# Attended rows of edgeless nodes: made in the neighbour-sum stage instead of the first normalisation

**Profile.** The page is one execution under the profiler, slowest core; times in us unless marked ns, Lnnn a source line. Parts: engine busy times, 40 slices in busy tenths (PEclk is TensorE's granted clock), DMA queues, the critical chain, the costliest instruction groups (busy, mean ns, idle before and its releaser), DMA issues. The chain is left out here.

```text
span 5583.9 us, 89887 instructions
## 1 busy us (share of the span) xinstructions
PE 3607.1 (65%) x16972; PEld 2264.6 (41%) x16972; DVE 3910.5 (70%) x15140; ACT 2967.4 (53%) x8824; POOL 2891.5 (52%) x2795
## 2 busy tenths in 40 slices
PE   6687533999997869999966577766300005347674
PEld 5523201999995434444444455444200001114342
DVE  7799765999997981222266577778578877848763
ACT  8825301555554545455477555555366655559752
POOL 0027676666664553222100467647777745367467
PEclk9999855999999999999999899988755555569987
DMA  8802111000004863333389888876322224232122
GB/s 283 274 21 49 40 50 40 31 30 31 30 31 122 198 158 91 90 92 92 94 304 312 264 272 281 285 229 190 124 77 75 75 70 137 91 117 68 46 83 67
DMA packets 511240, 700.18 MB, mean 125 GB/s; under 512 B 127093, under 2 KB 286325, under 8 KB 511065
## 3 DMA queue, kind: packets, MB, share of 16 engines
q1 hardware_dynamic: 420120, 552.71, 31.8%
q0 software_dynamic: 90944, 145.77, 9.3%
HBM read 385.67 MB, written 326.86 MB: 128 GB/s over the span
## 5 line engine op out<-in xcount | busy, mean ns | idle before, releaser
L1412 POOL DMA_INDIRECT edge_from_rows<-normed_stream,edge_twice x196 | 207.9, 1061 | 487.6 <-DVE edge_twice L1687 377.3
L1381 ACT ACTIVATE mlp_g<-mlp_psG,mlp_b 128x512 f32<-128x512 f32 x392 | 269.3, 687 | 332.0 <-PE mlp_psG L1357 331.6
L1396 DVE SCALAR_TENSOR_TENSOR mlp_u<-mlp_psU,mlp_b,mlp_t 128x512 f32<-128x512 f32 x98 | 73.5, 750 | 531.1 <-PE mlp_psU L1363 531.1
L1412 POOL DMA_INDIRECT mlp_attr_rows<-in_edge_attr,dst_edge x196 | 195.2, 996 | 458.0 <-DMA attr_sorted<-mlp_attr_rows 418.9
L1028 POOL DMA_INDIRECT attend_hs<-normed,attend_gidx x196 | 279.2, 1425 | 215.2 <-ACT attend_gidx L1110 182.1
L1176 PE MATMUL attend_psM<-ident,attend_prod 128*128 128x128 f32 x3136 | 382.3, 275 | 0.8 <-DVE attend_prod L1098 0.8
L1176 PEld LDWEIGHTS attend_psM<-ident,attend_prod 128*128 128x128 f32 x3136 | 375.1, 192 | 3.6 <-DVE attend_prod L1098 1.4
L2511 PE MATMUL fold_psF<-dst_through,ones 128*128 128x1 f32 x2 | 0.6, 347 | 571.0 <-PEq L140 571.0
L1357 PE MATMUL mlp_psG<-mlp_t,mlp_w 128*128 128x512 f32 x784 | 354.1, 594 | 12.8 <-ACT mlp_t L1375 12.8
L1363 PE MATMUL mlp_psU<-mlp_g,mlp_w 128*128 128x512 f32 x784 | 352.3, 592 | 0.0
L1419 POOL DMA_INDIRECT out<-fold_y,dst_last x196 | 194.1, 991 | 224.6 <-ACT fold_y L2479 174.4
(11 more groups left out here) (586 smaller groups left out, 12518.0 us busy)
## 6 DMA issues: line engine op xcount, KB each, us to landing
normed_stream<-norm_xh SPq DMA_DIRECT2D x98, 512.0 KB, 3.0
edge_xh<-normed_stream SPq DMA_DIRECT2D x196, 256.0 KB
norm_xin<-in_x SPq DMA_DIRECT2D x194, 256.0 KB, 3.4
normed<-norm_h SPq DMA_DIRECT2D x98, 256.0 KB, 3.2
attended<-norm_y SPq DMA_DIRECT2D x98, 256.0 KB, 3.3
moments_y<-attended SPq DMA_DIRECT2D x98, 256.0 KB
mlp_out<-moments_turned SPq DMA_DIRECT2D x98, 256.0 KB
mlp_y<-mlp_out SPq DMA_DIRECT2D x98, 256.0 KB
```

What stands on the lines that cost most here:

```text
L1381: nc.scalar.activation(g[:, u % 2, m, :], psG[m][:], ACT.Gelu, bias=b1[:, m:m + 1]).then_inc(G_sb, 1)
L1396: nc.vector.scalar_tensor_tensor(u_sb[:, u, :], psU[u % 2][:], b2[:], t[:, u, :], ALU.add, ALU.add).then_inc(U_sb, 1)
L1412: pool.indirect_dma_start(out=dst, out_offset=None, in_=table, in_offset=bass.IndirectOffsetOnAxis(ap=idx, axis=0), bounds_check=bound, oo ...
```

**Starting point.**

| quantity | value |
|---|---|
| median of 3 runs | 5590.42 us (5584.15 to 5598.61) |
| time of the profiled execution | 5585.61 us |
| span of the profiled execution | 5583.9 us |
| busy TensorE / VectorE / ScalarE / GpSimd | 3607.1 / 3910.5 / 2967.4 / 2891.5 us |
| moved by DMA | 700.18 MB, 125 GB/s in the mean |
| mean granted TensorE clock | 0.846 of full speed |

**Task.**

```python
def reference(x, src, dst, ...):
    edge_index = jnp.stack([src, dst])
    h = jnp.maximum(_layernorm(x, axis=-1), 0.0)
    x = x + _L0_gnn_ref(h, wq, bq, wk, bk, wv, bv, wo, bo, ..., edge_index, ...)
    ...

def _L0_gnn_ref(...):            # x here is h: 50,000 rows of 128
    A, B = edge_index            # 25,000 edges
    q = (x @ wq + bq).reshape(n, H, D)        # 8 heads of 16
    k = (x @ wk + bk).reshape(n, H, D)
    v = (x @ wv + bv).reshape(n, H, D)
    score = jnp.einsum('ehd,egd->ehg', q[A], k[B])
    ssum = jax.ops.segment_sum(score, A, num_segments=n)
    cnt = jax.ops.segment_sum(jnp.ones((A.shape[0],)), A, num_segments=n)
    score = ssum / jnp.maximum(cnt, 1.0)[:, None, None]
    score = jax.nn.softmax(score, axis=-1)
    out = jnp.einsum('ehg,egd->ehd', score, v).reshape(n, EMB)
    out = out @ wo + bo
    x = _batchnorm(out + x, g1, be1)
    ...
```

**Patch.** The turning, the product and the store of the attended rows leave the first normalisation. The preparation of the matrix and its bias goes to the stage of shared rows, whose result is kept in three new buffers (`HeadMix`). The neighbour sum loads every chunk of `normed` again, turns it on TensorE between the counting products, copies it out of PSUM on ScalarE (it was VectorE before), multiplies it by the matrix, copies the product out on ScalarE and stores it. In the first normalisation VectorE's and ScalarE's lists of phases lose their copies.

```diff
@@ -722,42 +722,21 @@
         sp.dma_start(dst, rows(x, c)).then_inc(sem, 16)
 
 
-def first_norm(nc, k, s, x, wv, bv, wo, bo, H, Y):
+def first_norm(nc, k, s, x, H):
 
 
     with Stage(nc, "norm0") as st:
         norm = Norm(nc, st, k)
         xin = st.sb("xin", [P, R, J, D])
         h = st.sb("h", [P, R, J, D])
-        hT = st.sb("hT", [P, R, CH])
-        y = st.sb("y", [P, R, J, D])
-        wv_sb, wo_sb, mean = st.sb("wv", [P, D]), st.sb("wo", [P, D]), st.sb("mean", [P, D])
-        wvT, wmean, wc = st.sb("wvT", [P, D]), st.sb("wmean", [P, D]), st.sb("wc", [P, D])
-        bv_sb, bv_cols, bo_sb = st.sb("bv", [P, 1]), st.sb("bv_cols", [P, P]), st.sb("bo", [P, D])
-        bias, rest, parts = st.sb("bias", [P, D]), st.sb("rest", [P, D]), st.sb("parts", [P, 2, D], BF16)
-        bias16, ones16 = st.sb("bias16", [P, J, D], BF16), st.sb("ones16", [P, P], BF16)
-        headi = st.sb("headi", [P, D], I32)
-        psT = [st.ps(f"psT{i}", [P, CH]) for i in range(2)]
-        psY = [st.ps(f"psY{i}", [P, CH]) for i in range(2)]
-        psW = st.ps("psW", [P, 4, P])
-        weights, prep, mixed, used = st.sem("weights"), st.sem("prep"), st.sem("mixed"), st.sem("used")
...
-                    sp.dma_start(dst[:], src).then_inc(weights, 16)
-                sp.wait_ge(blank, 4)
-                for i in range(3):
-                    sp.dma_start(bo_sb[32 * i:32 * i + 1, :], row(bo)).then_inc(weights, 16)
-
                 def load(c, u):
                     after(sp, h_done, c - R + 1)
...
-
-                def store2(c, u):
-                    sp.wait_ge(y_sb, c + 1)
-                    sp.dma_start(rows(Y, c), y[:, u]).then_inc(ys[u], 16)
-                each_phases(sp, n, [load, (3, store), (6, store2)], R)
+                each_phases(sp, n, [load, (3, store)], R)
                 all_landed(sp, hs, n)
-                all_landed(sp, ys, n)
-
-            @block.gpsimd
-            def _(pool):
-                pool.memset(bo_sb[:], 0.0).then_inc(blank, 1)
-                pool.memset(bv_cols[:], 0.0).then_inc(blank, 1)
-                pool.memset(parts[:], 0.0).then_inc(blank, 1)
-                pool.memset(ones16[:], 1.0).then_inc(blank, 1)
-
-                pool.iota(headi[:], [[-1, D]], base=D, channel_multiplier=1).then_inc(prep, 1)
 
             @block.vector
...
                 def stats(c, u):
                     if isinstance(c, int) and c == n - 1:
                         dve.wait_ge(xl[u], 16 * (c // R + 2))
...
 
                 def coefs(c, u):
                     norm.dve_coefs(dve, c, u, lambda: after(dve, h_done, c - R + 1))
-
-                def take(c, u):
-                    dve.wait_ge(hT_ps, c + 1)
-                    after(dve, y_ps, c - R + 1)
-                    nc.vector.tensor_copy(hT[:, u, :], psT[u % 2][:]).then_inc(hT_sb, 1)
-                each_phases(dve, n, [(1, coefs), (0, stats), (3, take)], R)
+                each_phases(dve, n, [(2, coefs), (1, stats)], R)
 
             @block.scalar
             def _(act):
...
-                    after(act, hT_ps, c - R + 1)
                     norm.act_apply(act, h[:, u], xin[:, u], c, u).then_inc(h_done, 1)
-
-                def take(c, u):
-                    act.wait_ge(y_ps, c + 1)
-                    sent(act, ys, c, u)
-                    nc.scalar.copy(y[:, u].rearrange("p j d -> p (j d)"), psY[u % 2][:]).then_inc(y_sb, 1)
-                each_phases(act, n, [(1, apply), (0, root), (4, take)], R)
-
-            @block.tensor
-            def _(pe):
...
-                    pe.wait_ge(h_done, c + 1)
-                    after(pe, hT_sb, c - 1)
-                    for j in range(J):
-                        last = nc.tensor.transpose(psT[u % 2][:, j * P:(j + 1) * P], h[:, u, j, :], k.ident[:])
-                    last.then_inc(hT_ps, 1)
-
-                def mix(c, u):
-                    pe.wait_ge(hT_sb, c + 1)
-                    after(pe, y_sb, c - 1)
-                    rows_product(nc, psY[u % 2], hT[:, u], wc, ones16, bias16[:].rearrange("p j d -> p (j d)")).then_inc(y_ps, 1)
-                each_phases(pe, n, [turn, mix], R)
+                each_phases(act, n, [(2, apply), (1, root)], R)
 
...
-def sum_neighbours(nc, k, s, plan, H, edges, carry, hold, key, other, weight, rec):
+def sum_neighbours(nc, k, s, plan, H, Y, mix, edges, carry, hold, key, other, weight, rec):
...
-        n, quads = s.echunks, s.tiles // R
-        assert s.tiles % R == 0 and quads <= n
+        h, y = st.sb("h", [P, R, J, D]), st.sb("y", [P, R, J, D])
+        hT = st.sb("hT", [P, 2, CH])
+        psH = [st.ps(f"psH{i}", [P, CH]) for i in range(2)]
+        psY = [st.ps(f"psY{i}", [P, CH]) for i in range(2)]
+        hl, ys = ([st.sem(f"{v}{i}") for i in range(R)] for v in ("hl", "ys"))
+        H_ps, H_sb, Y_ps, Y_sb = (st.sem(v) for v in ("H_ps", "H_sb", "Y_ps", "Y_sb"))
+        n, quads, m = s.echunks, s.tiles // R, s.chunks
+        assert s.tiles % R == 0 and quads <= n and m * 2 == s.tiles
         with st.run() as block:
 
             @block.sync
             def _(sp):
                 counts.sp_load(sp)
+
+                def load(c, u):
+                    after(sp, H_ps, c - R + 1)
+                    sp.dma_start(h[:, u], rows(H, c)).then_inc(hl[u], 16)
+
+                def store(c, u):
+                    sp.wait_ge(Y_sb, c + 1)
+                    sp.dma_start(rows(Y, c), y[:, u]).then_inc(ys[u], 16)
+                each_phases(sp, m, [load, (4, store)], R)
                 counts.sp_end(sp)
+                all_landed(sp, ys, m)
+
+            @block.scalar
+            def _(act):
+                def take_turned(c, u):
+                    act.wait_ge(H_ps, c + 1)
+                    after(act, Y_ps, c - 1)
+                    nc.scalar.copy(hT[:, u % 2, :], psH[u % 2][:]).then_inc(H_sb, 1)
+
+                def take(c, u):
+                    act.wait_ge(Y_ps, c + 1)
+                    sent(act, ys, c, u)
+                    nc.scalar.copy(y[:, u].rearrange("p j d -> p (j d)"), psY[u % 2][:]).then_inc(Y_sb, 1)
+                each_phases(act, m, [(1, take_turned), (2, take)], R)
 
             @block.gpsimd
             def _(pool):
@@ -929,7 +866,23 @@
             @block.tensor
             def _(pe):
                 counts.pe_turn(pe)
-                each(pe, s.tiles, lambda t, u: counts.pe_count(pe, t, u), R)
+
+                def count(c, u):
+                    for q in range(2):
+                        counts.pe_count(pe, c * 2 + q, u % 2 * 2 + q)
+
+                def turn(c, u):
+                    landed(pe, hl, c, u)
+                    after(pe, H_sb, c - 1)
+                    for j in range(J):
+                        last = nc.tensor.transpose(psH[u % 2][:, j * P:(j + 1) * P], h[:, u, j, :], k.ident[:])
+                    last.then_inc(H_ps, 1)
+
+                def product(c, u):
+                    pe.wait_ge(H_sb, c + 1)
+                    after(pe, Y_sb, c - 1)
+                    rows_product(nc, psY[u % 2], hT[:, u % 2], mix.w, mix.ones, mix.bias[:].rearrange("p j d -> p (j d)")).then_inc(Y_ps, 1)
+                each_phases(pe, m, [(0, count), (1, turn), (2, product)], R)
                 counts.pe_starts(pe)
                 pe.wait_ge(add_chain, n * J)
                 nc.tensor.matmul(psC[:], plan.carry[:], edges[:, s.T * D:], start=True, stop=True).then_inc(carried, 1)
...
-def shared_rows(nc, k, L1, L3, shift_rows, still_rows):
+class HeadMix:
+
+
+    def __init__(self, stack, nc):
+        self.w = stack.enter_context(nc.sbuf_tensor("mix_w", [P, D], F32))
+        self.bias = stack.enter_context(nc.sbuf_tensor("mix_bias", [P, J, D], BF16))
+        self.ones = stack.enter_context(nc.sbuf_tensor("mix_ones", [P, P], BF16))
+
+
+def shared_rows(nc, k, L0, L1, L3, shift_rows, still_rows, mix):
...
+                for dst, src in ((wv_sb, L0["wv"][:, :]), (wo_sb, L0["wo"][:, :]), (bv_sb, column(L0["bv"]))):
+                    sp.dma_start(dst[:], src).then_inc(weights, 16)
+                sp.wait_ge(blank, 4)
+                for i in range(3):
+                    sp.dma_start(bo_sb[32 * i:32 * i + 1, :], row(L0["bo"])).then_inc(weights, 16)
                 sp.wait_ge(loaded, 64)
+
+            @block.gpsimd
+            def _(pool):
+                pool.memset(bo_sb[:], 0.0).then_inc(blank, 1)
+                pool.memset(bv_cols[:], 0.0).then_inc(blank, 1)
+                pool.memset(parts[:], 0.0).then_inc(blank, 1)
+                pool.memset(mix.ones[:], 1.0).then_inc(blank, 1)
+
+                pool.iota(headi[:], [[-1, D]], base=D, channel_multiplier=1).then_inc(prep, 1)
...
@@ -1452,6 +1435,28 @@
 
             @block.vector
             def _(dve):
+                dve.wait_ge(prep, 1)
...
+                nc.vector.tensor_tensor(mix.w[:], psW[:, 2, :], k.ident[:], ALU.add)
+                nc.vector.tensor_tensor(bias[:], psW[:, 3, :], bo_sb[:], ALU.add).then_inc(used, 1)
+                dve.wait_ge(used, 2)
```

(68 more changed lines are left out.)

**After the run.** The edit hardly moved the run time (-0.16%).

| quantity | before | after |
|---|---|---|
| median of 15 runs | 5588.12 us | 5579.04 us |
| ratio after / before | | 0.9984, 95% interval 0.9976 to 0.9992 |
| time of the profiled execution (its span) | 5585.61 us (5583.9) | 5579.63 us (5577.7) |
| moved by DMA | 700.18 MB | 725.89 MB |
| mean granted TensorE clock | 0.846 | 0.87 |

The change is worth 9 us, 0.16%. The first stage lost its copies, its TensorE work and a third of its DMA traffic, and became only 17.5 us shorter. The rows that answer to the earlier trace rows show why: a timeline of VectorE, ScalarE and SyncE at the start and the end of the first stage of the kernel after (start, duration, engine, line, tiles; idle time before in brackets).

The account below looks back on a forecast made before the run. ScalarE seemed to bound the first normalisation, its loop with VectorE staying, and gathers the neighbour sum. Terms of -22, +5 and +10 us summed to -7 us: 5583 us, between 5558 and 5615.

Parts of the forecast that it names:

- the 57 us of the prediction: First normalisation: 98 copies of 0.58 us are busy that long, but removing them was not expected to save it all.
- the loop of ScalarE and VectorE would keep its length: First normalisation: 2.28 us a chunk expected without copies instead of 2.40, over 97 steps 12 us less.
- The head and the tail of the first stage: First normalisation: preparation before the first statistics leaves, about 6 us; copies after the last application leave, about 4 us.
- The preparation moved to the shared rows: Stage of shared rows: the preparation comes back there, in part behind its loads, +5 us.
- the gathers pace the neighbour sum: Neighbour sum: 196 gathers of 1.016 us plus 0.30 us of issue are 259 of the stage's 270 us.
- The 6 us that the forecast added for gathers that share the DMA with 51 MB more: Neighbour sum: 6 us added for gathers sharing the DMA with 51 MB more.
- The tail of that stage: Neighbour sum: 4 us added for the last product, copy and store behind the last count.
- TensorE fits into the neighbour sum if it gets the fast clock: Neighbour sum: 181 us moved plus about 47 us own work at full clock, 228 of 270 us.
- The way to a much slower kernel: Neighbour sum: clock stays half, TensorE needs about 456 us, kernel about 5760 us; slower by over 0.3% had 0.22.

**Why the prediction was right, and which of its terms were not.**

The prediction was a gain of 7 us, from 22 us saved in the first normalisation, 5 us paid in the stage of shared rows and 10 us paid in the neighbour sum. Measured were 9 us (ratio 0.9984, interval 0.9976 to 0.9992). Below, the root is ScalarE's square root of a chunk's variances, the coefficients are the scale and bias that VectorE makes from it, the application is ScalarE's normalising of the chunk with them, and a step is the time from one chunk's application to the next.

**The main cause.** The copies that left the first normalisation had filled a wait of ScalarE, and the wait stayed. In the changed kernel ScalarE waits 49.6 us in 98 places for VectorE's coefficients, and VectorE 56.3 us in 97 places for ScalarE's root, because the root of a chunk stands behind the application of the chunk ahead in ScalarE's list. With the copies, in the kernel before, ScalarE had waited 0.6 us for coefficients in 3 places. A step went from 2.40 to 2.34 us, though 98 copies of 0.56 us in the mean, 55 us of ScalarE, had gone (the 57 us of the prediction took 0.58 us, the length of the last ones, for all). Two runs together show that it is this order: with eight instead of four buffers alone the wait stayed at 0.50 us a chunk and the step at 2.34 us; with eight buffers, the root placed ahead of the application and the statistics ahead of the coefficients, the step fell to 1.73 us and the kernel took 5523.22 us, 56 us less than the changed kernel. The moved work itself cost little: without the reload, the turning, the product and the copies in the neighbour sum, with the stores kept, the kernel took 5582.55 us, the same ratio to the kernel before as with them; only the trace shows a price, 3.2 us behind the last gather.

**That the loop of ScalarE and VectorE would keep its length** was right. It was read from the first two applications of the kernel before, where no copy ran yet: they already followed each other after 2.28 us with 0.44 us of waiting. Its size was off: 2.28 us were forecast, 2.34 measured, since the wait grew to 0.50 us after the first chunks. So 97 steps gave 6 us, not 12. This is the term of the sum that was most mis-sized, together with the gathers below.

The Trainium skill ("Perfetto Trace Analysis", Optimization Strategy) says that a gap that comes back regularly on the engine that should be saturated can mean too few buffers for the next tile. Had that been the cause here, eight buffers alone would have shortened the step; they did not (2.34 us). Once the order was turned, it was the cause: with four buffers 88 waits for loads, 54.8 us, took the place of the wait for coefficients, and the step stayed at 2.32 us. Both had to go at once, since the two loops had nearly the same length.

**The head and the tail of the first stage**, forecast at 6 and 4 us, gave 7.0 and 4.5 us: the first statistics ran at 7.35 instead of 14.32 us, and four rounds of copies behind the last application were gone. **The preparation moved to the shared rows** was forecast at 5 us and cost 4.5 us (14.74 us for the stage instead of 10.24).

**That the gathers pace the neighbour sum** was right: 196 gathers took 256.6 us with the moved work, 257.7 us without it in the kernel before. The 6 us that the forecast added for gathers that share the DMA with 51 MB more were not there (-1.1 us). A mean gather took 1.011 us beside 221 GB/s and 1.016 us beside 47 GB/s. The tail of that stage, forecast at 4 us, was 3.3 us longer than in the kernel before (12.7 us from the last gather to the attention stage instead of 9.4), and 3.2 us longer than in the run without the moved work. The two errors, 6 us too much gained in the steps and 7 us too much paid for the gathers, nearly cancel; that the sum came so near owes something to that.

**That TensorE fits into the neighbour sum if it gets the fast clock** was right. It was busy 212 of 271 us at a granted clock of 0.93, where the forecast had 228 of 270. The parts of that sum were off: the counting was to halve from 93 to 47 us at the fast clock, but its products went from 0.508 to 0.348 us, by a third. An estimate by that ratio gives some 62 us of the 212 to the counting and some 150 to the moved work, instead of 47 and 181. Of the two levels, 1.2 and 2.4 GHz, the stage had had the lower one all along (0.50), with TensorE busy a third of the time. The way to a much slower kernel, half clock throughout, did not come.

**Where the expected worth of the change lies.** With the root first and eight buffers in both kernels, 5586.62 us with the copies in the first stage and 5523.22 us without them, moving the work is worth 63 us instead of 9; in the profiled executions some 8 us of that lie in a slower count in the first sort of the kernel with the copies, whose cause is open. The kernel before is then full (ScalarE 159.78 of 160 us, DMA share 1.00 at 342 GB/s), and only the changed kernel has time to free in its first stage. The same page of the Trainium skill says that a kernel whose most-contended engine changes between regimes may gain from interleaving them. The trace agrees as to the stage that takes the work, where it cost 3.2 us, but the stage that gives it up gained 17.5 us until its own order was changed as well. Not separated is which part of the eight-buffer run was needed, the buffers or the store's later place in SyncE's list, as the two were changed together; nor was the order turned on one of the two engines alone.

**What to carry to other kernels.**

Before you move work off an engine, look for a step in the trace at which that work does not run yet (here the first chunks): if the step is hardly shorter there, the work only fills a wait, and the trace says whose. Where two engines hand each other results, as here, each waits once a step and neither is full; put the short operation that the other engine needs ahead of the long one, and give the loop enough buffers at the same time, since either alone gave nothing here (5580.22 and 5582.2 us, against 5523.22 us with both), and in the kernel with the copies the order alone cost time (ratio 1.0035). Here a stage that gathers paced, with TensorE busy a third of the time, took the matrix work for 3.2 us.

**What the runs showed of the hardware.**

- Gathers by index were not slowed by other traffic: GpSimd's instruction for one of 128 rows of 512 bytes took a median of 0.997 us in the kernel before and in the kernel after, beside 49 and 238 GB/s in their stage, and VectorE waited 53.4 and 50.3 us in all for the rows to land.
- A DMA share of 0.97 at 321 GB/s was not the end: the kernel before with the turned order and eight buffers moved 342 GB/s in the same window of its first stage, at a share of 1.00.
- The granted TensorE clock of the neighbour sum rose from 0.50 to 0.93 when TensorE had 212 instead of 91 us of work in 270 us, and was 0.50 again, with 90 us, when the moved work was taken out. Its counting products took 0.348 us each in the kernel after and 0.508 us before, at the lower clock.
